# Routed expert tiles: one expert per 128-row tile, or two 64-row parts with an expert each

**Trace summary.** How to read it: one execution, slowest core, us unless ns; L and a number is a source line. 1 busy time by engine, 2 the same in 40 slices (tenths; PEclk the granted TensorE clock), 3 DMA queues, 4 the chain that set the end, 5 groups by cost and what they waited for, 6 DMA issues and landing times.

```text
span 712.3 us, 12771 instructions
## 1 busy us (share of the span) xinstructions
PE 677.7 (95%) x3719; PEld 551.6 (77%) x3720; DVE 337.6 (47%) x874; ACT 168.5 (24%) x379; POOL 177.3 (25%) x239
## 2 busy tenths in 40 slices
PE   7989999799999999989989988999999999999997
PEld 6764798699999995557578845578999999997656
DVE  6776783365444444044467656204344344441063
ACT  1445122222222220311316651201111111111120
POOL 0750673050000004750003314750000000001770
PEclk9999999999999999999999999999999999999999
DMA  9999742632222214895020073221222222221361
GB/s 327 395 377 288 236 145 74 220 113 74 74 69 65 73 59 114 260 379 215 0 81 39 2 295 107 100 104 52 74 72 66 68 74 70 69 66 54 108 182 49
DMA packets 60573, 94.14 MB, mean 132 GB/s; under 512 B 9728, under 2 KB 51584, under 8 KB 57216
## 3 DMA queue, kind: packets, MB, share of 16 engines
q1 hardware_dynamic: 54400, 77.00, 31.2%
q0 software_dynamic: 6144, 16.79, 7.4%
HBM read 59.68 MB, written 34.08 MB: 132 GB/s over the span
## 4 chain that ended last, share of the span: by engine, by line
PE 79%; DVE 6%; POOL 4%; issue 3%; DMA 3%; SPq 2%; ACT 2%; DVEq 0%; ACTq 0%; POOLq 0%
PE ps L1464 21%; PE ps L1480 20%; PE ps L1522 11%; PE ps L1510 10%; PE ps L1392 6%; PE ps L1276 5%; POOL queue L638 4%; PE ps L1341 3%; SPq L540 2%; PE ps L1369 2%; DMA units<-in_units 1%; PE ps L1320 1%; DVE small L1045 1%; DVE ring L921 1%; DVE z_all L889 1%
## 5 line engine op out<-in xcount | busy, mean ns | idle before, releaser
L1464 PEld LDWEIGHTS ps<-ring 128*128 128x128 f32 x1312 | 160.4, 193 | 7.6 <-issue 2.0
L1464 PE MATMUL ps<-ring 128*128 128x128 f32 x1312 | 161.4, 277 | 2.9 <-DVE ring L1148 2.8
L1480 PE MATMUL ps<-units,ring 128*128 x656 | 155.4, 380 | 1.1 <-issue 0.6
L1480 PEld LDWEIGHTS ps<-units,ring 128*128 128x128 f32 x656 | 118.3, 190 | 14.9 <-issue 2.1
L1522 PE MATMUL ps<-units,ring 128*128 128x256 f32 x512 | 113.9, 383 | 6.6 <-issue 3.7
L1522 PEld LDWEIGHTS ps<-units,ring 128*128 128x128 f32 x512 | 98.2, 192 | 24.8 <-issue 8.1
L1510 PE MATMUL ps<-znt,units 128*128 (+1 forms) x256 | 111.9, 594 | 2.7 <-DVE units L1133 1.0
L663 POOL DMA_INDIRECT z_all<-answer,pos_i x32 | 31.1, 973 | 305.1 <-DMA answer<-ring 295.9
L1510 PEld LDWEIGHTS ps<-znt,units 128*128 128x128 f32 x256 | 48.1, 190 | 61.1 <-issue 59.8
L1148 DVE COPY ring<-units 128x1024 f32 x82 | 60.5, 739 | 46.3 <-issue 46.1
L638 POOL DMA_INDIRECT queue<-z_all,pos_i x64 | 64.2, 1004 | 58.4 <-DVE table L1038 39.5
(11 more groups left out here) (158 smaller groups left out, 602.3 us busy)
## 6 DMA issues: line engine op xcount, KB each, us to landing
units<-in_units SPq DMA_DIRECT2D x24, 1024.0 KB, 11.0
z_all<-queue SPq DMA_DIRECT2D x82, 128.0 KB, 2.0
answer<-ring SPq DMA_DIRECT2D x82, 128.0 KB, 1.7
queue<-units SPq DMA_DIRECT2D x1, 5760.0 KB, 27.9
queue<-ring SPq DMA_DIRECT2D x1, 4736.0 KB, 32.3
units<-in_x_cols SPq DMA_DIRECT2D x4, 512.0 KB, 9.1
res<-in_x_rows SPq DMA_DIRECT2D x4, 512.0 KB, 9.9
units<-in_w1c SPq DMA_DIRECT2D x4, 512.0 KB, 5.3
```

The costliest lines, as they stand in the source:

```text
L1464: i = mm(ps[2 + s][:, c * P:(c + 1) * P], q_w1[:, s, k * HID + c * P:k * HID + (c + 1) * P], q_col[:, s, k, :], start=(k == 0), stop=(k == ...
L1480: i = mm(ps[6 + s][:, 0:D], q_hidc[:, s, c, :], flat[:, bass.ds(at + W2_AT + c * D, D)], start=(c == 0), stop=(c == HC - 1))
```

**Old kernel.**

| what | value |
|---|---|
| time, median of 3 (lowest to highest) | 718.37 us (718.32 to 720.04) |
| the profiled execution: time, span | 714.11 us, 712.3 us |
| TensorE busy (PE) | 677.7 us, 95% |
| weight loads (PEld) | 551.6 us, 77% |
| VectorE (DVE), ScalarE (ACT), GpSimd (POOL) busy | 337.6, 168.5, 177.3 us |
| chain that ended last, TensorE's share | 79% |
| of that the hidden product of the routed tiles (L1464) and their output product (L1480) | 21% and 20% of the span |

**Computes.**

```python
# layer 0: _moe, D = 256, E = 6, K = 2
logits = xn @ gate_w + gate_b
tw, ti = jax.lax.top_k(logits, K)
tw = jax.nn.softmax(tw, axis=-1)
w_full = jnp.sum(tw[..., None] * jax.nn.one_hot(ti, E, dtype=tw.dtype), axis=-2)
h = jax.nn.gelu(jnp.einsum('bsd,edh->besh', xn, ew1) + eb1[None, :, None, :], approximate=False)
eo = jnp.einsum('besh,ehd->besd', h, ew2) + eb2[None, :, None, :]
return jnp.einsum('bse,besd->bsd', w_full, eo)
...
# layer 1: 14 routed experts, top 2, and 2 shared ones
gates = jax.nn.softmax(xf @ router_w, axis=-1)
top_v, top_i = jax.lax.top_k(gates, TOP_K)
...
routed = jax.vmap(lambda rw_, W1_, W2_: _ffn(xf, rw_, W1_, W2_))(rms_w, w1, w2)   # silu(h @ W1) @ W2
routed_out = jnp.einsum('end,ne->nd', routed, masked)
```

**Patch.** An expert's share of the queue is padded to 64 rows instead of 128. A tile has still 128 rows, but each half has an expert of its own, so there are 35 tiles in layer 0 and 39 in layer 1. The hidden product of a tile becomes 32 calls instead of 8, with 64 weight columns and 64 moving columns each, alternating between the two column groups of the array; the output product becomes 8 calls instead of 4, one for each half in its own column group. The first matrix of both experts is copied for each tile (one by VectorE and one by ScalarE in layer 0, both by VectorE in layer 1), and ScalarE also copies the second matrix of the second expert. In layer 0 the biases are added in two halves. The transposes of two tiles stand together at every other step, and the buffers of the queue move from `ring` to `z_all`, `units` and `rot`.

```diff
 def routed_tiles(n_experts):
-    return (TOPK * T + n_experts * (P - 1)) // P
+    return -(-((TOPK * T + n_experts * (SEG - 1)) // SEG) // SEGS)     # SEG = 64, SEGS = 2
...
 # ScalarE, routed
+                    if l == 0 and st.has(W1_LAG):
+                        s, t = st.slot(W1_LAG), st.tile(W1_LAG)
+                        at = act.value_load(table[0:1, 0, bass.ds(t * SEGS + 1, 1)], min_val=EXPERT_SLOT[l] * UNIT, max_val=top_at)
+                        after(act, y.h, st, W1_LAG, 2)
+                        nc.scalar.copy(q_w1[:, s, 1, :], flat[:, bass.ds(at, W2_AT)])
+                        act.wait_ge(y.qt, t + 1)
+                        nc.scalar.copy(q_col[:, s, :, :].rearrange("p k t -> p (k t)"), ps[s][:, 0:D]).then_inc(y.qtc, 1)
                     if st.has(HID_LAG):
...
+                        at = act.value_load(table[0:1, 0, bass.ds(t * SEGS + 1, 1)], min_val=EXPERT_SLOT[l] * UNIT, max_val=top_at)
...
-                            nc.scalar.activation(hid, hid, ACT.Gelu).then_inc(y.ha, 1)
+                            nc.scalar.activation(hid, hid, ACT.Gelu)
...
-                            nc.scalar.activation(hid, ps[2 + s][:, :], ACT.Silu).then_inc(y.ha, 1)
+                            nc.scalar.activation(hid, ps[2 + s][:, :], ACT.Silu)
+                        if l == 0 or s == 0:
+                            nc.scalar.copy(spare[l][:, s * W2_AT:(s + 1) * W2_AT], flat[:, bass.ds(at + W2_AT, W2_AT)]).then_inc(y.ha, 1)
+                        else:
+                            nc.scalar.copy(spare[l][:, W2_AT:W2_AT + W2_AT // 2], flat[:, bass.ds(at + W2_AT, W2_AT // 2)])
+                            nc.scalar.copy(rot[:, :, :].rearrange("p k c -> p (k c)"),
+                                           flat[:, bass.ds(at + W2_AT + W2_AT // 2, W2_AT // 2)]).then_inc(y.ha, 1)
...
 # VectorE, routed
-                        V.tensor_copy(q_w1[:, s, :], flat[:, bass.ds(at, W2_AT)]).then_inc(y.w1, 1)
+                        if l == 0:
...
+                            V.tensor_copy(q_w1[:, s, 0, :], flat[:, bass.ds(at, W2_AT)]).then_inc(y.w1, 1)
+                        else:
+                            at = pair_of(DVE, 0, t, EXPERT_SLOT[l] * UNIT, top_at)
+                            after(dve, y.h, st, W1_LAG, 2)
+                            for a in range(SEGS):
+                                i = V.tensor_copy(q_w1[:, s, a, :], flat[:, bass.ds(at[a], W2_AT)])
+                            i.then_inc(y.w1, 1)
...
+                        for a in range(SEGS):     # layer 0, hidden bias
+                            of = slice(a * SEG, (a + 1) * SEG)
+                            i = V.tensor_tensor(q_hidc[:, s, :, of], ps[2 + s][:, :].rearrange("p (c t) -> p c t", c=HC)[:, :, of],
+                                                eb1_col[:, bass.ds(at[a], HC)].unsqueeze(2).broadcast_to([P, HC, SEG]), ALU.add)
+                        i.then_inc(y.hb, 1)
...
+                            for a in range(SEGS):     # layer 0, output bias
+                                of = slice(a * SEG, (a + 1) * SEG)
+                                i = V.tensor_tensor(q_out[of, s, :], ps[6 + s][of, 0:D], eb2_sb[of, bass.ds(at[a] * (D // HC), D)], ALU.add)
...
 # TensorE, routed
+                    if st.k % 2 == 0:
+                        if st.has(1):
+                            turn_rows(st, 1)
+                        if st.has(0):
+                            turn_rows(st, 0)
...
-                        for c in range(HC):
-                            for k in range(KC):
-                                i = mm(ps[2 + s][:, c * P:(c + 1) * P], q_w1[:, s, k * HID + c * P:k * HID + (c + 1) * P],
-                                       q_col[:, s, k, :], start=(k == 0), stop=(k == KC - 1))
+                        for a in range(SEGS):
+                            of = slice(a * SEG, (a + 1) * SEG)
+                            for c in range(HC):
+                                for k in range(KC):
+                                    for j in range(SEGS):
+                                        at = k * HID + c * P + j * SEG
+                                        i = mm(ps[2 + s][j * SEG:(j + 1) * SEG, c * P + a * SEG:c * P + (a + 1) * SEG],
+                                               q_w1[:, s, a, at:at + SEG], q_col[:, s, k, of], start=(k == 0), stop=(k == KC - 1))
...
                         for c in range(HC):
-                            i = mm(ps[6 + s][:, 0:D], q_hidc[:, s, c, :], flat[:, bass.ds(at + W2_AT + c * D, D)],
+                            mm(ps[6 + s][0:SEG, 0:D], q_hidc[:, s, c, 0:SEG], flat[:, bass.ds(at + W2_AT + c * D, D)],
+                               start=(c == 0), stop=(c == HC - 1))
+                            i = mm(ps[6 + s][SEG:P, 0:D], q_hidc[:, s, c, SEG:P], second_w2(l, s, c),
                                    start=(c == 0), stop=(c == HC - 1))
```

More of the change, by code:

```diff
@@ L21 @@
 U32 = mybir.dt.uint32
+DVE = mybir.EngineType.DVE
 ALU = mybir.AluOpType
@@ L43 @@
 WCHUNK = 1024
-RWIDE = (NT * 7, NT * 14)
+RWIDE = (NT * 7, NT * 15)
 NWCHUNK = TBLOCKS * D // WCHUNK
@@ L54 @@
 EXPERT_SLOT = (10, 2)
+SEG = P // 2
+SEGS = P // SEG
 def routed_tiles(n_experts):
-    return (TOPK * T + n_experts * (P - 1)) // P
-TILES = tuple(routed_tiles(e) for e in EXPERTS)
+    return -(-((TOPK * T + n_experts * (SEG - 1)) // SEG) // SEGS)
+PAIRS = tuple(routed_tiles(e) for e in EXPERTS)
+TILES = tuple(SEGS * n for n in PAIRS)
+assert all(n % 2 for n in PAIRS)
 _Q = math.sqrt(177.0)
@@ L181, in sem @@
             return ctx.enter_context(nc.semaphore(name))
-        queue = [nc.dram_tensor(f"queue{l}", (TILES[l] * P, D), F32, kind="Internal").ap() for l in range(2)]
-        answer = [nc.dram_tensor(f"answer{l}", (TILES[l] * P, D), F32, kind="Internal").ap() for l in range(2)]
+        queue = [nc.dram_tensor(f"queue{l}", (PAIRS[l] * P, D), F32, kind="Internal").ap() for l in range(2)]
+        answer = [nc.dram_tensor(f"answer{l}", (PAIRS[l] * P, D), F32, kind="Internal").ap() for l in range(2)]
         wbot_dram = nc.dram_tensor("wbot", (B, D, D), F32, kind="Internal").ap()
@@ L265, in two_layers, with rows_of, second_w2 @@
         hid_col = ring[:, :].rearrange("p (c t) -> p c t", c=2 * HC)
[L267 to L277, removed]
+        def rows_of(first, n):
+            return z_all[:, first:first + n, :].rearrange("p s d -> p (s d)")
+        q_col = rows_of(6, 2).rearrange("p (s k t) -> p s k t", s=2, k=KC)
+        q_hidc = rows_of(8, 4).rearrange("p (s c t) -> p s c t", s=2, c=HC)
+        q_out = z_all[:, 12:14, :]
+        q_row = z_all[:, 14:16, :]
+        q_w1 = ring[:, :].rearrange("p (s a n) -> p s a n", s=2, a=SEGS)
+        spare = (units[:, 5, :], rows_of(0, 6))
+        def second_w2(l, s, c):
+            if l == 1 and s == 1 and c >= HC // 2:
+                return rot[:, c - HC // 2, :]
+            at = (s * HC + c) * D
+            return spare[l][:, at:at + D]
         flat = units[:, :, :].rearrange("p s n -> p (s n)")
@@ L311, in two_layers @@
         mch = [masks[:, q * WCHUNK:(q + 1) * WCHUNK] for q in range(NWCHUNK)]
-        kron = units[:, 5, 0:P]
+        kron = units[:, 4, W2_AT:W2_AT + P]
         ident2 = units[:, 6, 4 * D:6 * D]
@@ L451, in two_layers, with pair_of @@
         UNITS1_LATE = (6, 7, 10, 11, 14, 15)
+        def pair_of(eng, row, t, min_val, max_val):
+            _, values = nc.values_load_multi_w_load_instructions(table[0:1, row, bass.ds(t * SEGS, SEGS)], engines=[eng],
+                                                                 min_val=min_val, max_val=max_val)
+            return values
         def all_scattered(eng, y):
@@ L543, in _ @@
                     ).then_inc(s_wst, 16)
-            sp.wait_ge(L[0].o, TILES[0])
-            sp.wait_ge(L[0].oc, TILES[0])
+            sp.wait_ge(L[0].o, PAIRS[0])
+            sp.wait_ge(L[0].oc, PAIRS[0])
             sp.wait_ge(s_wst, 16 * B * NWCHUNK)
@@ L654, in gather @@
                 for s in range(2):
-                    pool.wait_ge(y.ostore[s], 16 * ((TILES[l] + 1 - s) // 2))
+                    pool.wait_ge(y.ostore[s], 16 * ((PAIRS[l] + 1 - s) // 2))
                 if l == 0:
-                    pool.wait_ge(y.oc, TILES[0])
+                    pool.wait_ge(y.oc, PAIRS[0])
                 if l == 1:
@@ L794, in step @@
                             after(act, y.o, st, HID_LAG, 2)
-                            nc.scalar.activation(hid, ps[2 + s][:, :], ACT.Silu).then_inc(y.ha, 1)
[L796 to L800, removed]
+                            nc.scalar.activation(hid, ps[2 + s][:, :], ACT.Silu)
[5 more added lines that the diff above has]
+                                           flat[:, bass.ds(at + W2_AT + W2_AT // 2, W2_AT // 2)]).then_inc(y.ha, 1)
                 if l == 0:
                     act.wait_ge(s_res, NT)
-                pipeline(act, TILES[l], STORE_LAG, step)
+                pipeline(act, PAIRS[l], STORE_LAG, step)
```

(56 more changed lines are left out.)

19 lines of the change are left out of this document (9 added, 10 removed).

**After the run.** Slower: a run takes 3.0% more time than it did.

The changed kernel takes 737.79 us (median of 4, 735.98 to 742.34) against 718.6 us: ratio 1.0303, 95% interval 1.0274 to 1.0332. It is slower by 3%, where 713 us were forecast.

The account below looks back on a forecast made before the run. The prediction took TensorE to bound both routed stages, with ScalarE and VectorE becoming layer 0's limit after the change. 15 us less in layer 1, 9 more in layer 0 and 1 more for routing gave 713 us, range 692 to 744.

Parts of the forecast that it names:

- Both stages are bound by TensorE, and fewer tiles are worth 31 us: Both routed stages: TensorE is the limit; at an unchanged price of a tile the change removes 31 us.
- Column groups run together, short records cost at most 40 ns: Hidden product: 64 short records, two at a time, at most 40 ns each, so 2.6 us instead of 1.95.
- 4.0 us a tile in layer 1: Layer 1's routed stage: 39 tiles at 4.0 us plus 3 give 159 us, 15 less.
- The helpers hold layer 0 at 4.2 us: Layer 0's routed stage: ScalarE and VectorE become the limit at about 4.2 us a tile, 150 us, 9 more.
- a tile costs 4.6 us everywhere, 749 us: Both routed stages: short matmuls at 40 ns or worse, 346 us instead of 315; slower by over 0.3% had chance 0.37.
- The larger table in the routing adds about 1 us: Routing: its larger table adds about 1 us.

Follow-up runs that it names:

- the best version: Changed kernel with TensorE's register load moved to the step's start and no bounds comparisons behind routed-tile register loads on TensorE, VectorE and ScalarE: 710.14 us, ratio 0.9899.

**Why the prediction was wrong.**

The change made the kernel slower by 3.0% (718.6 to 737.8 us), and the main cause is one register load on TensorE. A tile went from 3.73 to 4.48 us, in both layers, and 0.52 us of these 0.75 us are the load of the output product's weight address, which stands between the hidden product and the output product. Moved to the start of the step, and nothing else, it brought a tile of layer 1 to 3.96 us and the kernel from a ratio of 1.030 to 1.0045 (1.0021 to 1.0069), some 18 us. The instruction itself was there before the change, and cost nothing: made twice, it left the old kernel at 0.9997 (0.9961 to 1.0034) and took the new one to 1.109 (1.105 to 1.114). The trace shows why: in the changed kernel the output product starts 0.9 to 1.0 us after the load; before the change the load started 2.0 us ahead of the output product's turn, after it 0.6 us.

The balance of the two stages, at the steady prices: 8 tiles fewer at 3.73 us give 30 us; 74 tiles dearer by 3.96 - 3.73 = 0.23 us for the short records and the transposes take 17 us; 74 times 0.52 us for the load take 39 us. That is 26 us more, where the stages grew by 22.0 us and the span of the profiled executions by 24.2 us (the ends of the stages carry no full tile). Moving the load gave back less than the 39 us, because layer 0 then runs into VectorE at 4.35 us a tile.

Point by point:

- "Both stages are bound by TensorE, and fewer tiles are worth 31 us": right. 82 - 74 = 8 tiles at 3.73 us are 30 us.
- "Column groups run together, short records cost at most 40 ns": right. Two records take 58 ns where the groups alternate, and one takes 58 ns with the groups one after the other, which cost 73 us. The hidden product became 1.86 to 2.02 us, below the 2.6 us that was the bound.
- "4.0 us a tile in layer 1": this is the step that failed. It measured 4.48 us, and the stage 180.0 us instead of 159. The 4.0 counted products, transposes and changes of shape, and came within 0.04 us of what these cost (3.96 once the load is out of the way); the last part of it was taken, not worked out, so the closeness is partly luck. It left out that TensorE's own register load stops being hidden when what runs in front of it is 64 records of 29 ns instead of 16 of 111 ns. Register loads were priced in the forecast, on ScalarE and VectorE, and not on the engine that bounds the kernel.
- "The helpers hold layer 0 at 4.2 us": right in kind for VectorE, not for ScalarE, and without effect in the kernel as changed, since TensorE at 4.48 us was slower (the stage took 156.9 us instead of 150). It showed as soon as the load was moved: 4.35 us a tile in layer 0 against 3.96 in layer 1. The helper is VectorE, whose five register values a tile are in the way: two of them taken away gave 4.00 us a tile, all five without their bounds comparisons 4.08. ScalarE's loads shortened as well gave nothing more (710.14 against 710.07 us), though its copies were priced about right (1.03 us measured, 1.1 forecast).
- The rival, "a tile costs 4.6 us everywhere, 749 us", came near the time by luck: it took short matmuls for slow, and they are not (29 ns in the mean).
- "The larger table in the routing adds about 1 us": what lies outside the two stages grew by 2.2 us in all, 2.1 of them ahead of layer 0's stage (131.5 to 133.6 us), where the routing of that layer stands. What took longer there was not taken apart.

A part of the gain is thus in the kernel, and two costs of its instruction streams hide it: with the load early and no bounds comparisons the same design takes 710.1 us, 1.0% less than the kernel before (ratio 0.9899, 0.9868 to 0.993). The 30 us of the fewer tiles do not come back whole, because 17 us of them go to the dearer tiles. Loading the tiles' rows earlier, or turning them at another place, gave nothing (ratios 1.0006, 1.0038 and 1.0018, with the early load): the late rows in the chain were a consequence of VectorE's pace. What stays open is why the transposes of layer 0 take 0.16 us more for two tiles than those of layer 1 in the best version.

**What to carry to other kernels.**

When a product is cut into many short instructions, ask not only what the array needs for them but what the engine's instruction stream had been hiding: a register load or a compare between two products is free as long as the work still ahead of the array when it starts lasts longer than it takes (2.0 us against 0.9 to 1.0 here), and what is lacking shows as a pause when it doesn't (0.6 us against 0.9 to 1.0). Put such loads ahead of the short instructions, behind long ones; doubling a load in the kernel before and in the changed one is a cheap test of which of the two it is, and the load's own records in the trace say when it starts. On a helper that loads several register values a tile, count those with its busy time: VectorE at 2.3 us of work a tile held a loop of 4.35 us.

**What the runs showed of the hardware.**

- A register load on TensorE took 0.31 us and the comparison of its value 0.15 and 0.02 us more. A second one between two products lengthened the pause from 0.36 to 1.00 us, and the kernel by 0.75 us a tile; without the two comparisons a tile with one load took 4.18 us instead of 4.48. On VectorE the load of a pair of values took 0.54 us and each comparison 0.19 us.
- Two column groups overlap only where their calls alternate: two records of 64 by 64 columns start every 58 ns alternating, one every 58 ns in turn. On the full array a record with 128 weight columns that moves 64 columns starts every 112 ns, as one that moves 128 did.
- Four full-array transposes between products in column groups took 0.59 us, against 0.44 us for four among full-array products, and the hidden product behind them 2.02 us, against 1.86 behind an output product: the two changes of shape cost at most 0.15 + 0.16 = 0.31 us for two tiles.
